# Six fp32 transposes per step: in a row, or one by one between the projection matmuls

**Trace summary.** How to read it: one execution, slowest core, us unless ns; L and a number is a source line. 1 busy time by engine, 2 the same in 40 slices (tenths; PEclk the granted TensorE clock), 3 DMA queues, 4 the chain that set the end, 5 groups by cost and what they waited for, 6 DMA issues and landing times.

```text
span 902.2 us, 22694 instructions
## 1 busy us (share of the span) xinstructions
PE 866.8 (96%) x7700; PEld 766.1 (85%) x7700; DVE 770.8 (85%) x2005; ACT 238.7 (26%) x651; POOL 157.8 (17%) x582
## 2 busy tenths in 40 slices
PE   6579999999999999899999999989999999999996
PEld 4368888888888888788888888878888888888885
DVE  3778888989889899789899888889888998989962
ACT  5312222222232222232222322222322223211111
POOL 0011211112112121112121121111121211211111
PEclk9779999999999999999999999999999999999998
DMA  8399889897889988778987888977778997779600
GB/s 292 57 314 230 214 222 260 217 267 214 203 193 247 263 237 245 166 196 242 244 254 214 209 217 215 255 228 236 199 217 197 243 268 246 218 174 242 219 25 25
DMA packets 141030, 194.48 MB, mean 216 GB/s; under 512 B 21536, under 2 KB 71456, under 8 KB 140960
## 3 DMA queue, kind: packets, MB, share of 16 engines
q1 hardware_dynamic: 107168, 176.70, 72.7%
q10 hardware_dynamic: 33792, 16.85, 6.4%
HBM read 176.69 MB, written 16.84 MB: 215 GB/s over the span
## 4 chain that ended last, share of the span: by engine, by line
PE 93%; DVE 3%; issue 2%; ACT 1%; DMA 0%; DVEq 0%; POOL 0%; POOLq 0%; SPq 0%
PE acc L487 25%; PE acc L489 25%; PE acc L485 25%; PE ps_w L466 9%; PE ps_t L436 6%; PE ps_x L427 3%; DVE w L719 1%; DVE v L767 0%; DVE mask L702 0%; DVE xT L642 0%; DMA a_sb<-in_L_gnn_a 0%; ACT v L595 0%; PE acc L417 0%; ACT dj L589 0%; DVE st L679 0%
## 5 line engine op out<-in xcount | busy, mean ns | idle before, releaser
L487 PE MATMUL acc<-v,w 128*128 128x257 f16 x2048 | 562.9, 275 | 0.0
L485 PE MATMUL acc<-v,w 128*128 128x257 f16 x2048 | 558.4, 273 | 0.0
L489 PE MATMUL acc<-v,w 128*128 128x257 f16 x2048 | 556.4, 272 | 0.0
L719 DVE SCALAR_TENSOR_TENSOR w<-s1r,cq,ps_t 128x512 f32<-128x512 f32 x512 | 348.4, 742 | 0.2 <-DVE cq L709 0.2
L485 PEld LDWEIGHTS acc<-v,w 128*128 128x128 f16 x2048 | 198.4, 97 | 30.5
L489 PEld LDWEIGHTS acc<-v,w 128*128 128x128 f16 x2048 | 201.9, 99 | 26.1
L487 PEld LDWEIGHTS acc<-v,w 128*128 128x128 f16 x2048 | 199.1, 97 | 25.9
L702 DVE TENSOR_SCALAR mask<-adj_q 128x2048 fp8e4<-128x2048 int32 x128 | 176.7, 1380 | 4.7 <-issue 4.7
L556 ACT ACTIVATE yb<-yb,nb,rs 128x256 f32<-128x256 f32 x128 | 76.9, 601 | 290.0 <-POOL nb L402 290.0
L572 ACT ACTIVATE xT<-ps_x 128x256 f16<-128x256 f32 x128 | 49.0, 383 | 315.7 <-PE ps_x L427 315.6
L395 POOL TENSOR_TENSOR ve<-mv,consts 128x1 f32<-128x1 f32 x128 | 24.3, 190 | 523.5 <-DVE mv L685 523.1
(11 more groups left out here) (57 smaller groups left out, 277.1 us busy)
## 6 DMA issues: line engine op xcount, KB each, us to landing
adj_q<-in_adj SPq DMA_DIRECT2D x128, 1024.0 KB, 10.3
xr<-in_x SPq DMA_DIRECT2D x34, 512.0 KB, 12.7
out_y<-yb ACTq DMA_DIRECT2D x32, 512.0 KB, 9.4
xg<-in_x SPq DMA_DIRECT2D x31, 512.0 KB, 5.1
s1r<-s_rows SPq DMA_DIRECT2D x31, 256.0 KB, 4.2
s_rows<-words ACTq DMA_DIRECT2D x32, 2.0 KB
w_sb<-in_L_gnn_W SPq DMA_DIRECT2D x1, 256.0 KB, 2.6
a_sb<-in_L_gnn_a SPq DMA_DIRECT2D x1, 2.0 KB, 2.5
```

The costliest lines, as they stand in the source:

```text
L485: mm = pe.matmul(out, w_half[:, gpar, t, HIGH, c * P:(c + 1) * P], v[:, par, t, HI, 0:DV], start=(t == 0), stop=False)
L487: mm = pe.matmul(out, w_half[:, gpar, t, HIGH, c * P:(c + 1) * P], v[:, par, t, LO, 0:DV], start=False, stop=False)
L489: mm = pe.matmul(out, w_half[:, gpar, t, LOW, c * P:(c + 1) * P], v[:, par, t, HI, 0:DV], start=False, stop=(t == NT - 1))
L719: last = nc.vector.scalar_tensor_tensor(out=w[:, slot, c * TQ + j], in0=s1r[:, slot], scalar=cq[:, c % 2, j:j + 1], in1=edges[:, j * GR:(j ...
```

**Starting point.**

| what | value |
| --- | --- |
| time, median of 3 (lowest, highest) | 907.66 us (906.27, 909.56) |
| profiled execution: time, span | 904.09 us, 902.2 us |
| PE busy, mean granted clock | 866.8 us (96%), 0.984 |
| VectorE (DVE), ScalarE (ACT), GpSimd busy | 770.8 us (85%), 238.7 us (26%), 157.8 us (17%) |
| chain that ended last | PE 93%, DVE 3%, issue 2%, ACT 1% |
| PE idle until xT (DVE), until x (DMA), until the mask (DVE) | 9.2 us in 8 waits, 7.4 us in 1, 5.9 us in 3 |
| mask transposes, x transposes, projection matmuls | 512, 242, 768 records |
| store of the words of the second group issued (ACT's queue) | at 28.44 us |
| PE busy from 60 to 200 us, from 200 to 400 us | 140.0 us, 197.4 us |

**Reference program.**

```python
# x: (8, 2048, 256) f32, adj: (8, 2048, 2048) int32, W: (256, 256), a: (512, 1)
Wh = einsum('bnd,od->bno', x, W)
s1, s2 = Wh @ a[:256, 0], Wh @ a[256:, 0]
e = leaky_relu(s1[:, :, None] + s2[:, None, :], negative_slope=0.2)
e = where(adj > 0, e, -9e15)
h = einsum('bij,bjd->bid', softmax(e, axis=-1), Wh)
out = layernorm(x + h, axis=-1)          # eps 1e-5, no scale or bias
```

**Modification.** In steps with both, the four mask transposes and two x transposes are issued each ahead of one of the six projection matmuls. Where a step has no mask transposes, the two of x stand ahead of the fifth and the sixth projection matmul. Steps of the last batch, without a projection, put a mask transpose behind each of the first four triples of the attention sum. The waits for the mask and for the old weights stay ahead of the first transpose, and the waits of the x transposes and of the projection now stand there too.

```diff
--- before.py
+++ after.py
@@ -421,23 +421,29 @@
 
             PARTS = ((0, 0), (1, 0), (0, 1))
 
-            def x_tile(u, rows=xg):
-
-                for kb in range(KB):
-                    mm = pe.transpose(ps_x[:, kb * P:(kb + 1) * P], rows[:, u // 4, u % 4, kb * P:(kb + 1) * P], ident[:])
-                mm.then_inc(xT_ps, 1)
+            def turn_x(u, kb, rows=xg):
+
+                mm = pe.transpose(ps_x[:, kb * P:(kb + 1) * P], rows[:, u // 4, u % 4, kb * P:(kb + 1) * P], ident[:])
+                if kb == KB - 1:
+                    mm.then_inc(xT_ps, 1)
+
+            def turn_mask(c, i):
+
+                t = c * TQ + i
+                mm = pe.transpose(ps_t[c % 2][:, i * P:(i + 1) * P], mask[:, t * P:(t + 1) * P], ident[:])
+                if i == TQ - 1:
+                    mm.then_inc(maskT_ps, 1)
 
             def mask_quad(m, c):
 
                 wait(pe, mask_ok, m + 1)
                 wait(pe, w_ok, m - 1)
                 for i in range(TQ):
-                    t = c * TQ + i
-                    mm = pe.transpose(ps_t[c % 2][:, i * P:(i + 1) * P], mask[:, t * P:(t + 1) * P], ident[:])
-                mm.then_inc(maskT_ps, 1)
+                    turn_mask(c, i)
 
             pe.wait_ge(x_in[0], 16)
-            x_tile(0)
+            for kb in range(KB):
+                turn_x(0, kb)
             pe.wait_ge(wt_lo_ok, 1)
 
             def group(b, gp, gpar, par):
@@ -445,8 +451,8 @@
                     at = At(b, gp, gpar, c, par)
                     s, G, n, m = at.s, at.G, at.s + 16, at.s + 4
                     if at.split:
-                        mask_quad(m, c)
-
+                        wait(pe, mask_ok, m + 1)
+                        wait(pe, w_ok, m - 1)
                     if at.xpose or at.proj:
                         wait(pe, xT_ok, n + 1)
                     if at.xpose:
@@ -457,12 +463,16 @@
                         elif c == 3:
 
                             wait(pe, x_in[(gpar + 1) % 2], 32 * at.b + 16 * at.gp + 16 * ((gpar + 5) // 2))
-                        x_tile((gpar * 4 + c + 1) % 8, xr if first else xg)
                     if at.proj:
 
                         wait(pe, lo_ok, n - 1)
                         for kb in range(KB):
-                            for xp, wp in PARTS:
+                            for j, (xp, wp) in enumerate(PARTS):
+                                k = kb * len(PARTS) + j
+                                if k < TQ and at.split:
+                                    turn_mask(c, k)
+                                elif k >= TQ and at.xpose:
+                                    turn_x((gpar * 4 + c + 1) % 8, k - TQ, xr if first else xg)
                                 mm = pe.matmul(ps_w[c % 2][:, 0:NM], xT[:, c % 2, xp, kb, :], wt_hl[:, wp, kb, :],
                                                start=(kb == 0 and xp + wp == 0), stop=(kb == KB - 1 and wp == 1))
                         mm.then_inc(wh_ps, 1)
@@ -488,6 +498,8 @@
                                            start=False, stop=False)
                             mm = pe.matmul(out, w_half[:, gpar, t, LOW, c * P:(c + 1) * P], v[:, par, t, HI, 0:DV],
                                            start=False, stop=(t == NT - 1))
+                            if at.split and not at.proj and t < TQ:
+                                turn_mask(c, t)
                         mm.then_inc(acc_ps, 1)
 
             run(pe, group)
```

**Outcome.** Run time went up by 0.59%.

The changed kernel takes 914.07 us (median of 5 runs, 910.53 to 915.2) beside 907.87 us (median of 5, 906.27 to 909.56): ratio 1.0059, 95% interval 1.0032 to 1.0085. In a later set, on one chip, the same two kernels gave 911.0 us (6 runs, 910.75 to 911.44) and 905.9 us (11 runs): 1.0058, interval 1.0045 to 1.0071. So the change makes the kernel slower, by 0.6%. The profiled execution of the changed kernel took 910.53 us, span 908.7 us; that of the kernel before is one of its quick ones (904.09 us, where 26 later runs of it had a median of 908.69 us), so the 6.5 us between the two spans is a little more than fits the second pair of medians (5.1 us).

What follows compares the result with a forecast made beforehand. The prediction took TensorE, busy 96% of the span, to bound the kernel. Nothing per steady step and 3.5 us at the start, added to 907.7 us, gave 911.2 us; it predicted 911 us, range 905 to 916.

Steps and rivals of the forecast that it cites:

- slower as the likeliest way: Whole kernel: slower 0.50, within 0.3% 0.37, faster 0.13.
- the sum of 911.2 us: Whole kernel: 907.7 us plus 3.5 us from the start, with nothing per steady step.
- Nothing changes in the steady steps: Steady steps on TensorE: alternating should again give 12 slots of 110 ns, 1.32 us, so nothing per step.
- a hope to hide these loads: Transposes' weight loads: alternation saves some 10 ns for each of 750, 7.5 us, about 903.7 us; faster 0.13.
- The late x^T in steady steps is absorbed: Steady steps: x^T comes 0.55 us later, needed about 5 us on, VectorE 85% busy, so no cost.
- The main cause: Projection steps before step 0: x at places 5 and 7 of 8 is ready about 0.5 us later.
- 7 x 0.5 = 3.5 us: Start: ten steps precede the words stored at 28.44 us, VectorE's other work covers some; 3.5 us taken.
- Nothing absorbs the delay: Start: the store releases s1r at 38.28; x rows behind it let PE continue at 48.88; the 3.5 us stays whole.

**Why the prediction was right, and where its sum was not.**

The forecast was 911 us with a range of 905 to 916 us, slower as the likeliest way. The time was 914.07 us beside 907.87 us, and 911.0 beside 905.9 us in a second set. Direction and range held. The size came out through a term that was half of what it should have been and another, taken as nothing, that gave part of the delay back. That the sum of 911.2 us lies so near is partly luck.

**Nothing changes in the steady steps: right.** The prediction read from equal starts (0.11 us whatever stood next to a transpose) that alternating is free. In the changed kernel the twelve instructions of a step take 1.32 us as before, and from step 1 to the last matmul both kernels take 833 us within 0.1 us. With the alternation in all steps with masks and only the starting steps as before, the kernel took 908.3 us beside 908.69 us (ratio 1.0006, 0.9989 to 1.0023). The Trainium skill, page "TensorE: Matmul & The Clock Gate", section "Weight-path perf modes", says that fast weight load is not used for fp32. The traces agree that an fp32 load is longer (142 to 144 ns for the masks' beside 97 to 103 ns for fp16), yet no slot grew by it, alone or in a row; a hope to hide these loads would have had nothing to hide.

**The late x^T in steady steps is absorbed: right.** In the changed kernel VectorE finished `xT` at 404.96 us for a step that starts at 409.35 us.

**The main cause, x^T late in the sixteen steps ahead of the first sum: right in kind.** There, no attention sum keeps PE busy, and a step is a circle: x transposes, ScalarE's copy (0.39 us), VectorE's (0.43 us), the next step. Moving the transposes from the first two places of eight to the fifth and seventh lengthens the circle. With the two issued in a row at that late place and everything else as before, the kernel took 910.4 us beside 905.9 us (ratio 1.0052, 1.0037 to 1.0067), nearly the whole of the change's 1.0058. With them one by one at the first and third place it took 908.7 us beside 908.69 us. With the starting steps as before and all others alternated, 908.3 us beside 908.69 us. So the place costs and the alternation does not.

**The term of the sum that was mis-sized: "7 x 0.5 = 3.5 us".** The prediction let seven starting steps grow by 0.5 us each, and with them the load of the broadcast row `s1r`, which waits for words made from the projections and stands ahead of the later loads on SyncE's queue. That load came 7.0 us later (45.27 instead of 38.28). The 0.5 us for the place is confirmed: with four matmuls added to each starting step of the changed kernel, so that PE idled less, a step with the late x^T took 1.88 us beside the 1.37 us of the kernel before, and s1r's load came 3.6 us later (41.89). But without the added matmuls a step took 2.63 us. The other 0.75 us is TensorE's rate. In the kernel before PE had no idle time from 9.0 to 12.7 us and then went from 0.21 to 0.11 us a matmul, about the ratio of its two levels (1.2 and 2.4 GHz). The change puts 0.72 us of idle time into each 2.63 us, and the slots stay at 0.21 us up to 27 us. Idle time brought by a later x^T kept the slower rate, and the slower rate delayed x^T further. I had priced the delay at the faster rate of a step that I had read at 14.44 us.

**"Nothing absorbs the delay": wrong, and the path through x was not the one that set the first sum.** The prediction led from s1r's load through the rows of x behind it to PE. Those rows landed only about 2.5 us later than before (load issued at 45.66 us and landed in 5.6 us, where it had been 38.67 and 10.1 us), and PE did not wait for them: it went on at 53.38 us with an `xT` that VectorE made behind four weight instructions (from 49.07 us) and a mask (51.72). In both kernels the first attention sum then followed the adjacency load, which also stands behind s1r's. VectorE sat idle until that load allowed the mask of the fifth piece of the adjacency, at 51.03 us before and at 56.46 us in the changed kernel, and made the next `xT` behind it. So of the 7.0 us at s1r's load 5.4 were left at this mask and 5.8 at the first matmul of the sum, and a wait of 1.48 us for `xT` ahead of step 1 made them 6.6.

What gave some back was the landing of the loads. In the kernel before, the load of x was issued at 38.67 us and the store of the third group's words at 38.90 us; in the changed kernel at 45.66 us, the store only at 47.03 us. Over the eight profiled executions x took 10.1, 11.7, 12.8 and 11.5 us to land where its load and the store were issued within 0.9 us of each other, and 5.6, 5.9, 5.6 and 5.4 us in the four with the load 1.4 to 2.0 us ahead (the changed kernel is two of these). From the issue of the adjacency load to the start of its mask it was 11.9, 13.3, 16.0 and 13.1 us in the first four and 10.3, 11.0, 10.8 and 11.1 us in the others. That store moves 2.0 KB in single words. No run took the store away, so this part rests on the pattern and the cause isn't shown.

**What stays open.** The changed start without the alternation behind it took 910.98 us beside 908.69 us (1.0044), and the full change 1.0059 and 1.0058. The intervals overlap. Part of a difference can be read from the rows: from the start of VectorE's late mask to the first matmul of the sum it was 3.99 to 4.06 us in the three kernels whose mask transposes need not wait for `xT`, and 4.46 to 4.54 us in four with the gathered waits (3.59 us in the one with added matmuls). So the gathered wait cost about 0.5 us at step 0. Whether it costs more at step 1, where the changed kernel waited 1.48 us for `xT` in one profile and not at all in the other, was not separated from the scatter. That scatter is large: with x^T only one slot later s1r's load was issued at 38.86 us, yet step 1 began at 66.99 us, 1.4 us sooner than in the second profile of the changed kernel, where the load was issued at 45.12 us. Only the medians over many runs, and not these single marks, show what the delay costs.

**What to carry to other kernels.**

An order of instructions that is free in the steady part must be priced again for the steps that fill the pipeline: there the same result may be the next link of a circle through several engines, and every slot that it comes later is paid in every step. Issue what other engines wait for first, and keep the work that only PE needs behind it. Where a step's idle time grows, look whether TensorE still reaches its faster rate in that stretch, and price the delay at the rate that it will then have. And follow the delay through every load that stands behind the late one: the first that is thought of need not be the one that is waited for.

**What the runs showed of the hardware.**

- The fp32 transpose of 128x128 and the fp16 matmul of 257 to 259 columns take the same 0.11 us from start to start (0.21 us at the slower rate), and alternating the two kinds costs nothing: 1.32 us for six of each, in a row or one by one.
- The slower rate does not show in the granted clock of this stretch. Windows of PE from 15 to 18 us, the kernel before and then the changed one (us, PE busy and instructions, granted clock, DMA share, GB/s):

```profile
15.00:18.00 3.00, 2.38 (x20) 1.00 1.05 387
```

```profile
15.00:18.00 3.00, 2.28 (x11) 1.00 1.05 387
```

Both read 1.00, but 20 instructions started in the first and 11 in the second, 0.11 and 0.21 us apart. The starts must be read, not the clock column alone.

- A 512 KB load landed in 10.1 to 12.8 us in the four executions in which a 2.0 KB store of single words was issued within 0.9 us of it, and in 5.4 to 5.9 us in the four in which the store came 1.4 to 2.0 us later; that the store is the cause was not tested. The Trainium skill, "DMA: Bandwidth & Descriptors", section "Rules for kernel authors", says that a transfer whose last dimension is not contiguous becomes one descriptor per element; the trace agrees, with 1,584 packets of the store's queue for three such stores of 512 words up to 56 us of the kernel before.
- In the kernel before and in the changed one, two of the steps take 9.3 to 9.4 us instead of 6.64: they end where the second and the third pass of the kernel's loop over pairs of batches begin (steps 48 and 80). With 64 matmuls added ahead of the loop there were four such steps, 10.8 us more than regular ones in all; but a kernel without them, which differed from the changed one only in the starting steps, had three (9.69, 8.35 and 9.21 us). The Trainium skill, "Runtime: NRT & Kernel Launch", section "Instruction fetch mechanics", says that a taken branch outside the prefetched pages stalls an engine until its instructions are fetched. The place fits, but no run tested it.
